# A language-model block on one core: low-rank rows split into bf16 parts at two places of an iteration, a reordered prelude, and a GpSimd share of 640 in place of 512

### What is the reference?

```python
h = base_weight[x] + einsum('bsr,rd->bsd', lora_A[x], lora_B) * 2.0      # rank 8
n = layernorm(h)
q, k, v = n @ Wq.T, n @ Wk.T, n @ Wv.T                                  # 8 heads of 32
o = causal_linear_attention(q, k, v); z = cumsum(k, axis=1)
o = o / maximum(abs(sum(q * z, -1)), 1.0)
h = h + (rmsnorm(o) * norm_w).reshape(...) @ Wo.T

x = act_qdq(layernorm(h))                    # round(x / s) * s, s = max|x| / 32767
up, gate = act_qdq(x @ qdq4(w_up).T), act_qdq(x @ qdq4(w_gate).T)
sig = clip(round(sigmoid(gate) * 65536), 0, 65535) / 65536
silu = act_qdq(gate * sig)
h = h + act_qdq(silu * up) @ qdq4(w_down).T
```

### Which lines change?

The rows of a group of four tiles are split in two steps. `part_rows` (top part, and the remainder) stays where `part_lora` was, `part_lora_rest` (the other two parts) comes at the end of the iteration; in iteration 1 both come late. GpSimd may fetch the next rows once the remainder is made. In the prelude the rows of the first tile are split alone, the other three in iteration -1. ScalarE takes over three fills and the bf16 copies of `lora_b`; the factor 2 of the low-rank term moves into the addition that makes h. The weights' maxima are taken one by one as each load lands, with that of Wo and that of norm_w apart in place of that of their product, and the scale of Wo is the product of two powers; the scaling of Wo, its parts and the factors for reading back come later. The causal mask is made in iteration -1, and the gathers have another order. GpSimd's share of the silu product is 640 of 1536 in all 16 halves, and its copy of the gate has a buffer of its own.

```diff
...
         u16 = [w[:].rearrange("p k n -> p (k n)").bitcast(I16) for w in (gate_hi, gate_lo)]
 
-        SHARE = HALF // 3
-        share_gate = gate_hi[:].rearrange("p k n -> p (k n)").bitcast(F32)[:, 0:SHARE]
+        SHARE = 5 * HALF // 12
+        share_gate = sb("share_gate", [P, SHARE])[:]
 
...
          INVERSE) = (scales[:, n:n + 1] for n in range(14))
 
-        EXP = scales[:, 14:18].bitcast(I32)
-        TO_F16, FROM_F16 = scales[:, 18:21], scales[:, 21:24]
-        TO_F16_ATTN, FROM_F16_ATTN = scales[:, 24:28], scales[:, 28:32]
-        Q, K, V, O = range(4)
+        EXP = scales[:, 14:19].bitcast(I32)
+        TO_F16, FROM_F16 = scales[:, 19:22], scales[:, 22:25]
+        TO_F16_ATTN, FROM_F16_ATTN = scales[:, 25:30], scales[:, 30:35]
...
                 if not fixed(n) or n:
                     hold_on_idx(pool)
-                    pool.wait_ge(lora_parted, n)
+                    pool.wait_ge(lora_rest_ready, n)
                 pool.tensor_copy(lora_slot[:].unsqueeze(2), idx_by_slot[:, :, at(n, 1)]).then_inc(lora_slots_ready, 1)
...
             pool.wait_ge(idx_ready, 1)
             lora_slots(0)
+            pool.tensor_copy(idx_slot[:].unsqueeze(2), idx_by_slot[:, :, 0:1]).then_inc(slot_ready, GT)
             pool.wait_ge(lora_slots_ready, 1)
-            gather_lora(range(GT))
-            pool.tensor_copy(idx_slot[:].unsqueeze(2), idx_by_slot[:, :, 0:1]).then_inc(slot_ready, GT)
+            gather_lora([0])
             pool.wait_ge(slot_ready, GT)
             gather(0)
+            gather_lora((1, 2, 3))
             gather(1)
-            constants()
 
             def iteration(g, u):
                 fetch = due(g, u) and due(g, u + GT)
...
                     pool.tensor_tensor(rstd[:, (u + 1) % 2, norms], vareps[:, (u + 1) % 2, norms],
                                        minus_half[:, norms], ALU.pow).then_inc(rstd_ready, 1)
                 if fixed(g) and GT * g + u == 0:
-                    gather_lora((2, 3))
+                    gather_lora((0, 1, 2))
                     gather(3)
-                if fetch:
+                elif fixed(g) and GT * g + u == 1:
+                    gather_lora([3])
+                    gather(0)
+                    gather(1)
+                elif fetch:
                     gather(u)
                 next_rows = u == 1 and due(g, 0) and due(g, 2 * GT)
                 c = u - 2
...
                     pool.tensor_tensor(onorm[:, c % 2], sumsq[:, c % 2], minus_half[:], ALU.pow
                                        ).then_inc(onorm_ready, 1)
                 if fixed(g) and GT * g + u == -1:
+                    causal_mask()
                     gather(2)
                     lora_slots(1)
                     pool.wait_ge(lora_slots_ready, 2)
-                    gather_lora((0, 1))
                 if u > 0 and due(g, 0) and due(g, 2 * GT):
...
-            for c in range(HALVES - 1):
+            for c in range(HALVES):
 
...
-            act.wait_ge(consts_ready, 1)
-
-            def high_weights():
+            act.wait_ge(lora_b_loaded, 16)
+            copy(lora_b_stack[0:32, :], top_half(lora_b2[0:32, :])).then_inc(lora_b_ready, 1)
+            for cleared, value in ((state, 0.0), (state_new, 0.0), (v_ring, 1.0)):
+                flat = cleared.rearrange("p a b c -> p (a b c)")
+                copy(flat, ones[:, 0:1].to_broadcast([P, flat.shape[1]]), value).then_inc(rings_cleared, 1)
+            for n, rows in ((1, slice(32, 64)), (3, slice(64, 96))):
+                act.wait_ge(lora_b_rest, n)
+                copy(lora_b_stack[rows, :], top_half(lora_b2[rows, :])).then_inc(lora_b_ready, 1)
+
+            def high_weights(which):
                 act.wait_ge(attn_scales_ready, 1)
-                for n in range(4):
+                for n in which:
+                    if n == O:
+                        act.wait_ge(wo_normed_ready, 1)
+                        act.wait_ge(attn_scales_ready, 2)
                     copy(attn_w_part(n, 0), attn_w_full(n), TO_F16_ATTN[:, n:n + 1]).then_inc(attn_w_hi, 1)
 
             def two_blocks(bank, k=0):
...
 
             def iteration(g, u):
                 if fixed(g) and GT * g + u == -1:
-                    high_weights()
+                    high_weights(ATTN_W_ORDER[:3])
+                    act.wait_ge(rings_cleared, 3)
                 for n in weights_due(GT * g + u - 1 if fixed(g) else None):
...
 
+                    if fixed(g) and GT * g + u == 0:
+                        act.wait_ge(attn_scales_ready, 2)
                     tile_wait(act, kv_done, g, c)
...
+                if fixed(g) and GT * g + u == 0:
+                    high_weights(ATTN_W_ORDER[3:])
                 c = u - 4
...
 
-            def part_lora(n):
-
-                tiles = at(n * GT, GT)
-                for u in range(GT):
-                    dve.wait_ge(lora_gathered[u], n * 16 + 16)
-                rest_top = top_half(lora_rest.rearrange("p t r -> p (t r)")).rearrange("p (t r) -> p t r", t=GT)
+            def part_rows(n, rows, rest_ready):
+
+                tiles = at(n * GT + rows.start, rows.stop - rows.start)
+                top, rest = lora_top[:, rows], lora_rest[:, rows]
                 hold_on_idx(dve)
-                dve.tensor_copy(lora_stack[:, tiles, :, 0], copies(lora_top))
+                dve.tensor_copy(lora_stack[:, tiles, :, 0], copies(top))
                 if not fixed(n) or n:
                     dve.wait_ge(lora_parted, n)
-                dve.tensor_tensor(lora_rest, lora_ring, lora_top, ALU.subtract
-                                  ).then_inc(lora_rest_ready, 1)
-                dve.wait_ge(lora_rest_ready, n + 1)
+                dve.tensor_tensor(rest, lora_ring[:, rows], top, ALU.subtract).then_inc(rest_ready, 1)
+
+            def part_rest(n, rows, rest_ready, done):
+
+                tiles = at(n * GT + rows.start, rows.stop - rows.start)
+                rest = lora_rest[:, rows]
+                rest_top = top_half(lora_rest.rearrange("p t r -> p (t r)")).rearrange(
+                    "p (t r) -> p t r", t=GT)[:, rows]
+                dve.wait_ge(rest_ready, n + 1)
                 hold_on_idx(dve)
                 dve.tensor_copy(lora_stack[:, tiles, :, 1], copies(rest_top))
-                dve.tensor_tensor(lora_stack[:, tiles, :, 2], copies(lora_rest), copies(rest_top), ALU.subtract
-                                  ).then_inc(lora_parted, 1)
-
-            def scale_lora_b():
-                dve.wait_ge(lora_b_loaded, 16)
-                link(dve.tensor_scalar(lora_b2[0:96, :], lora_b2[0:96, :], LORA_SCALING, None, ALU.mult))
-                dve.tensor_copy(lora_b_stack[0:32, :], top_half(lora_b2[0:32, :]))
-                for rows in (slice(32, 64), slice(64, 96)):
-                    link(dve.tensor_tensor(lora_b2[rows, :], lora_b2[rows, :], top_half(lora_b2[rows, :]),
-                                           ALU.subtract))
-                link(dve.tensor_copy(lora_b_stack[32:64, :], top_half(lora_b2[32:64, :])))
-                link(dve.tensor_tensor(lora_b2[64:96, :], lora_b2[64:96, :], top_half(lora_b2[64:96, :]),
-                                       ALU.subtract))
-                dve.tensor_copy(lora_b_stack[64:96, :], top_half(lora_b2[64:96, :])).then_inc(lora_b_ready, 1)
+                dve.tensor_tensor(lora_stack[:, tiles, :, 2], copies(rest), copies(rest_top), ALU.subtract
+                                  ).then_inc(done, 1)
+
+            def part_first_row():
+                dve.wait_ge(lora_gathered[0], 16)
+                part_rows(0, slice(0, 1), first_rest_ready)
+                part_rest(0, slice(0, 1), first_rest_ready, first_row_parted)
+
+            def part_lora(n):
+                first = 1 if fixed(n) and n == 0 else 0
+                for u in range(first, GT):
+                    dve.wait_ge(lora_gathered[u], n * 16 + 16)
+                part_rows(n, slice(first, GT), lora_rest_ready)
+
+            def part_lora_rest(n):
+                part_rest(n, slice(1 if fixed(n) and n == 0 else 0, GT), lora_rest_ready, lora_parted)
+
+            def largest_weight(n):
+                dve.wait_ge(attn_w_loaded[n], 16)
+                dve.tensor_reduce(maxima[:, n:n + 1], attn_nat[:, n], AX.XY, ALU.max, apply_absolute_value=True)
 
             dve.wait_ge(x_loaded, 16)
             dve.tensor_copy(idx_rows, idx_raw).then_inc(idx_rows_ready, 1)
             dve.wait_ge(idx_turned, 1)
             dve.tensor_copy(idx[:].rearrange("p (c b g) -> p b g c", c=2, b=B),
                             turn_bank[:, 0:TILES].rearrange("p (b g c) -> p b g c", b=B, c=2)).then_inc(idx_ready, 1)
-            for cleared, value in ((state, 0.0), (state_new, 0.0), (v_ring, 1.0)):
-                dve.memset(cleared, value).then_inc(rings_cleared, 1)
-
-
-            scale_lora_b()
-            for n in range(3):
-                dve.wait_ge(attn_w_loaded[n], 16)
```

(154 more changed lines are left out.)

### What does the profiler show before the change?

How to read it: one execution, slowest core, us unless ns; L and a number is a source line. 1 busy time by engine, 2 the same in 40 slices (tenths; PEclk the granted TensorE clock), 3 DMA queues, 4 the chain that set the end, 5 groups by cost and what they waited for, 6 DMA issues and landing times.

```text
span 571.4 us, 12108 instructions
## 1 busy us (share of the span) xinstructions
PE 522.9 (92%) x3943; PEld 347.3 (61%) x3943; DVE 430.2 (75%) x854; ACT 376.7 (66%) x730; POOL 217.1 (38%) x259
## 2 busy tenths in 40 slices
PE   3689999999999998998689999999998999899997
PEld 2367787778787887886434444443333444368886
DVE  7668888888888888887534555699998999925542
ACT  1446666767676766554446566899993977599770
POOL 6566677777776775444200000255551000000000
PEclk9999999999999999999989999999999999999999
DMA  3511111111111110100000000000000000023533
GB/s 101 176 39 39 31 38 30 38 37 37 37 37 28 37 37 31 30 20 20 18 2 0 1 0 0 1 0 0 0 0 1 1 0 0 0 75 111 171 125 108
DMA packets 18993, 20.86 MB, mean 37 GB/s; under 512 B 2704, under 2 KB 17680, under 8 KB 18960
## 3 DMA queue, kind: packets, MB, share of 16 engines
q1 hardware_dynamic: 16160, 16.01, 8.5%
q0 software_dynamic: 2560, 4.33, 3.1%
q10 hardware_dynamic: 240, 0.10, 0.1%
HBM read 12.04 MB, written 8.39 MB: 36 GB/s over the span
## 4 chain that ended last, share of the span: by engine, by line
PE 63%; DVE 15%; issue 10%; POOL 7%; ACT 4%; DVEq 1%; DMA 0%; POOLq 0%; ACTq 0%
PE side_ps L1632 7%; PE scores_ps L1566 3%; PE scores_ps L1700 3%; PE scores_ps L1705 3%; PE scores_ps L1701 3%; PE side_ps L1700 3%; PE side_ps L1701 3%; PE side_ps L1705 3%; POOL big L675 3%; PE side_ps L1677 2%; PE side_ps L1526 2%; PE side_ps L1584 2%; PE side_ps L1789 2%; PE side_ps L1617 2%; PE side_ps L1788 2%
## 5 line engine op out<-in xcount | busy, mean ns | idle before, releaser
L681 ACT ACTIVATE big<-side_ps 32x66 f32<-32x66 f32 (+4 forms) x265 | 81.1, 320 | 58.7 <-PE side_ps L1584 15.6
L681 ACT ACTIVATE quant<-big,scales 128x1536 int16<-128x1536 f32 (+3 forms) x52 | 75.7, 1464 | 13.2 <-DVE scales L980 13.2
L643 POOL TENSOR_TENSOR onorm<-sumsq,minus_half 128x8 f32<-128x8 f32 x32 | 53.3, 1667 | 32.6 <-DVE sumsq L1250 32.6
L1632 PE MATMUL side_ps<-big 128*128 128x33 f32 x512 | 59.8, 272 | 0.0
L1632 PEld LDWEIGHTS side_ps<-big 128*128 128x128 f32 x512 | 59.7, 192 | 0.0
L1329 DVE TENSOR_REDUCE absmax<-big 128x1 f32<-128x1536 f32 (+1 forms) x32 | 55.9, 1749 | 2.5 <-DVE big L1389 1.6
L681 ACT ACTIVATE big<-side_ps,scales 128x256 f32<-128x256 f32 x96 | 38.6, 472 | 26.4 <-PE side_ps L1526 25.7
L1216 DVE TENSOR_TENSOR big<-scores_ps,xregion 128x512 f32<-128x512 f32 x64 | 43.6, 682 | 0.6 <-PE scores_ps L1566 0.6
L668 POOL TENSOR_SCALAR gate_hi<-quant 128x512 f32<-128x512 int16 x15 | 9.3, 618 | 81.2 <-ACT quant L681 79.0
L1700 PE MATMUL scores_ps<-xregion,up_hi 128*128 (+1 forms) x96 | 36.5, 380 | 3.6 <-DVE up_absmax L1336 2.3
L1700 PE MATMUL side_ps<-xregion,up_hi 128*128 (+1 forms) x96 | 36.5, 380 | 2.8 <-DVE up_absmax L1336 2.8
(11 more groups left out here) (187 smaller groups left out, 1399.9 us busy)
## 6 DMA issues: line engine op xcount, KB each, us to landing
h_kept<-big SPq DMA_DIRECT2D x32, 128.0 KB
xregion<-h_kept SPq DMA_DIRECT2D x8, 512.0 KB, 4.0
out_h<-xregion SPq DMA_DIRECT2D x16, 256.0 KB, 2.3
xregion<-in_L_ffn_w_up SPq DMA_DIRECT2D x1, 768.0 KB, 5.2
xregion<-in_L_ffn_w_gate SPq DMA_DIRECT2D x1, 768.0 KB, 7.1
xregion<-in_L_ffn_w_down SPq DMA_DIRECT2D x1, 768.0 KB, 8.8
big<-in_L_tok_lora_A,lora_slot POOLq DMA_INDIRECT x32, 2.4
big<-in_L_tok_base_weight,idx_slot POOLq DMA_INDIRECT x32, 2.8
```

The costliest lines, as they stand in the source:

```text
L643: pool.tensor_tensor(onorm[:, c % 2], sumsq[:, c % 2], minus_half[:], ALU.pow).then_inc(onorm_ready, 1)
L681: return act.activation(dst, src, ACT.Copy, scale=scale)
L1632: last = pe.matmul(lo_bank[:, h * DV:(h + 1) * DV], probs[:, c % 2, h % HG, h // HG], v_ring[:, c % GT, h], start=False, stop=(h == H - 1) ...
```

### How fast was the old version?

| what | value |
|---|---|
| time, median of 3 runs (lowest to highest) | 573.71 us (572.27 to 574.28) |
| profiled execution: its time, its span | 573.21 us, 571.4 us |
| mean granted TensorE clock | 0.996 |
| busy over the span: TensorE, VectorE, ScalarE, GpSimd | 92%, 75%, 66%, 38% |
| busy in 0 to 20 us (of 20.00): TensorE, VectorE, ScalarE, GpSimd | 7.25, 14.77, 4.75, 12.21 us |
| busy in 64 to 290 us (of 226.00) | 210.46, 189.03, 143.39, 137.79 us |
| busy in 370 to 430 us (of 60.00) | 54.85, 58.87, 58.97, 32.57 us |
| ScalarE in the silu pass: starts of four successive makings of gate integers | 385.68, 389.99, 394.30, 398.60 us |
| GpSimd in the silu pass, of one half: copy, clip, multiply | 0.62, 0.61, 1.28 us |

### What happened to the run time?

Faster: a run takes 0.68% less time than it did.

The changed kernel took 568.87 us (median of 9 runs, 567.01 to 570.57) beside 572.27 us (571.63 to 574.28) for the kernel before, a ratio of 0.9932 with a 95% interval of 0.9917 to 0.9946. The means are 3.9 us apart, the medians 3.4 us. Timed once more beside the kernel before, with four runs, it gave 0.9901 (0.9863 to 0.9938). The profiled execution took 568.78 us.

A forecast was written before the change was run, and what follows sets the result against it. VectorE was taken to bound the prelude and silu pass, TensorE most pipeline iterations, waiting for VectorE at u = 1. Terms 3.5 + 1.8 + 1.6 = 6.9 us, less 0.7 us, gave 567.5 us, range 564.5 to 570.8 us.

The forecast's parts named there:

- the range: Whole kernel: predicted time between 564.5 and 570.8 us; faster by over 0.3% was given 0.90.
- the places: Three places touched: the prelude, the pipeline iteration with u = 1, and the silu pass.
- the largest term, the reordered prelude: Prelude before the first normalised tile: fills, scaling and splits leave VectorE's path, for a gain of 3.5 us.
- collisions: Tiles 0 and 1: VectorE's postponed work collides with them, so 0.7 us is taken off the sum.
- The postponed work before the second tile: Before the first projection: three rows' parts and the factors for reading back are new there, about 1.5 us.
- the term of the sum: Prelude: its entry in the forecast's sum, 3.5 us gained.
- The split: Pipeline, u = 1: second step of 0.54 us leaves the path in six later groups, 0.3 us gained each, 1.8 us.
- The silu pass: Silu pass, VectorE the limit: 128 elements fewer bring each half from 4.46 to 4.33 us; 1.6 us net.
- the 0.3 us given back at the end: Last half of the silu pass: VectorE must wait for GpSimd's clip and product, losing 0.3 us.
- The count of fourteen halves: Silu pass: about 0.13 us saved per half was counted over 14 halves.
- the 1.9 us of the sum: Silu pass: gain over 14 halves before 0.3 us is given back in the last half.

### Why the direction was right and the gain too large

The forecast was 6.2 us less, to 567.5 us; measured were 568.87 us, 0.68% less (0.54 to 0.83%), which is 3.9 us of 572.27 us. The direction, the range and the places were right. The time came nearer to the forecast than the gain did, by luck: the kernel before took 573.71 us where the forecast starts, and 572.27 us beside the changed one. The step that failed is the largest term, the reordered prelude.

**Main cause of the outcome.** The traces give the change two steady gains, 2.4 us from the later second split step and 1.0 us from the larger GpSimd share, together as much as the medians differ. Of the reordered prelude, which started 4.75 us earlier and was 3.4 us ahead at the third tile, little reached the steady state: at tile 4 (the fifth) the changed kernel was 0.8 us behind the kernel before in one trace and 0.8 us ahead in another, and with prelude and fill alone changed it was 1.1 us ahead. The lead went to 1.74 us of VectorE work moved into the fill, which cost about 1.0 us, and to falls of TensorE's clock to half while the pipeline filled, which cost 2.9 us in the first of the two traces and 1.45 us in the other. The kernel before had lost 1.74 us to such a fall in its gate pass. The changed kernel's two runs with a mean clock of 0.999 took 567.01 and 566.15 us, 4.6 and 5.3 us below the fastest run of the kernel before beside each.

**The prelude was to give 3.5 us, less 0.7 us for collisions; 0.8 us more to 1.1 us less was measured at tile 4.** The forecast was that VectorE's own work held the first tile and that fills, scaling and splits taken off it would bring the tile forward. That much is right: the sum of the first tile came at 10.76 us in place of 15.51 us. The postponed work before the second tile was put at 1.5 us and cost 1.5 us (6.55 us from tile 0 to tile 1 became 8.08 us), so at tile 2 the kernel was 3.4 us ahead, close to the term of the sum. What was mis-sized is the next 10 us. With prelude and fill alone changed, the lead was 4.45 us at tile 0, 2.83 us at tile 2, 1.50 us at tile 3, 1.11 us at tile 4 and 0.99 us at the last tile. One part of the loss follows from one line of the diff, the first maxima of the MLP weights in iteration 1 in place of iteration 0. In the kernel before, this reduction stood in a gap. The timeline of VectorE and GpSimd there:

```profile
24.57 1.74 DVE L1074 TENSOR_REDUCE big<-xregion 128x48 f32<-128x1536 f32 x1
...
28.15 0.95 POOL L581 DMA_INDIRECT big<-in_L_tok_base_weight,idx_slot  x1 [0.30 <-issue]
...
29.45 0.57 POOL L621 TENSOR_TENSOR rstd<-vareps,minus_half 128x1 f32<-128x1 f32 x1 [0.15 <-POOL idx_slot L614]
```

VectorE could not go on to the next tile before GpSimd had issued four gathers and made `rstd`, so 1.74 us there cost nearly nothing. In the changed kernel four gathers run from 21.10 to 25.88 us, and the reduction comes after them, at 27.95 us, between the tile's normalisation and its low part; the chain of waits shows it with 1.67 us. What it costs is seen best at full clock. A variant with matmuls added that nobody reads had its third tile at the same moment as the kernel before and full clock from there on. In it TensorE stood 0.81 us waiting for the low part behind the reduction, and from GpSimd's `rstd` to the sum of tile 4 it took 12.26 us, against 11.27 us before, 1.0 us more. That this is the reduction is read from the chain and the wait; no run had it back in its old place. At the very end of iteration 1 it was no better placed. Tile 4 came at 39.55 us at full clock, as the next mask and the next sum waited behind it in VectorE's queue, and VectorE first stood 0.78 us for low-rank rows that GpSimd had asked for at 27.07 us only.

The other part is the clock. From the matmul that follows this wait to the sum of tile 4 the changed kernel took 11.25 us in one trace and 9.80 us in another, and the variant with the added matmuls, at full clock, 8.35 us. So the falls cost 2.9 and 1.45 us, and the sum had no term for them. At full clock tile 4 would have come at about 38.5 us, 2.2 us ahead of the kernel before; that is an estimate from 30.14 and 8.35 us. By it the fill costs 1.2 us of the 3.4 us at full clock, where the forecast had 0.7 us off for VectorE's postponed work and GpSimd's gathers. No trace has this order of work with full clock all the way, and whole runs do not confirm the estimate: with prelude and fill alone changed, the two runs with a mean clock of 0.997 were 0.8 us faster than those of the kernel before.

**The split was to give 1.8 us; it gave 2.4.** The forecast was that of 0.54 us moved in a group about 0.3 would be gained, as the iteration's end has little slack. The slack was there: with this part alone, the interval at the group's start fell from 8.3 to 7.7 us in three groups, 0.6 us each, no less than the 0.54 us that were moved, and by 0.1 to 0.4 us in the three others. In the changed kernel the moved step ran from 125.77 us, and the first operation of the next iteration followed it at 126.08 us, where in the kernel before the one of that place had itself waited 0.18 us for GpSimd.

**The silu pass was to give 1.6 us; it gave 1.0.** With the 0.6 us too little of the split, this cancels in the sum, by luck. The size per half was right (4.46 to 4.33 us; 0.13 forecast), and so was the 0.3 us given back at the end (0.35, VectorE waiting 0.85 us for GpSimd's product where a shorter product had saved part of it). The count of fourteen halves was wrong, and fourteen times 0.13 is 1.8 us, not the 1.9 us of the sum. Of the fifteen intervals between VectorE's products ten became shorter (nine from 4.46 to 4.33 us, one from 4.98 to 4.83); the first four (4.05, 4.47, 5.61 and 4.47 us before, 4.06, 4.52, 5.56 and 4.45 after) and the last (4.16 and 4.17) did not move, so something else than VectorE's product sets them. Ten times 0.13 is 1.3 us, and less 0.35 us it is 1.0 us.

**The clock.** In the changed kernel the granted clock is 0.50 (1.2 GHz) from 30 to 36 us; TensorE had been busy for 0.44 of the 2 us from 26 to 28 us before that. In a second trace of the same kernel it is back at full by 34 us. With the maxima moved to the end of iteration 1 it did not fall there, though TensorE was busy for the same 0.44 us. The Trainium skill, "TensorE: Matmul & The Clock Gate", Part 1, says that the number of slow matmuls at a kernel's start varies from run to run of the same kernel. The two traces vary in the same way at a later place, with 6.8 and 3.4 us at half between 28 and 37 us. The section Terms of that page of the Trainium skill puts the penalty at the throttled time times one less the ratio, which for 6.8 us at half is an estimate of 3.4 us. The traces show less, 2.9 us at tile 4, and the measurement decides; for the first 0.6 us of that stretch TensorE stood waiting for VectorE. Whether the new order of the prelude makes the fall likelier is open: three of five traces with it had one between 28 and 37 us, none of three without it, and the added matmuls did not settle it.

**What stays open in the timing.** The parts alone gave ratios of 0.9990, 0.9991 and 0.9978, each to about 0.0018, which adds up to 0.4%, 2.4 us, and not to the 4.5 us of the traces. For the split alone 2.4 us lie outside the interval of its ratio. Its runs had a lower mean clock (0.977 to 0.992) than nearly all of the kernel before, and its profiled trace shows falls around 275 and 500 us. Whether that is the reason was not tested, and a mean clock is a weak witness, as the last section shows.

### What carries over to other kernels?

An early start is worth what is left of it at the first tile in steady state. Follow the lead tile by tile, compare only traces whose clock is the same in the stretch, and for each operation that moves to a later iteration look up what it used to hide behind; work hidden behind another engine's wait is free only there. To move work out of an engine's critical stretch into the same iteration's end is worth all of it when that end has slack, and with loops it is counted in each pass. When a balance between two engines is shifted, count the intervals that ran at the slower one's pace in the trace, not those in the code.

### What did the runs show of the hardware?

The clock's falls of some 3 to 7 us at half speed came between 28 and 37 us, between 275 and 294 us, near 500 us and at the end, not all in each execution, and moved stretches that no edit touched by 0.9 to 1.7 us. A difference of 0.2% between two medians of ten runs says little here, while the stretches of the MLP passes, where no fall struck them, repeated to 0.05 us.

And the granted clock of the profile did not show every slow stretch. In the kernel before it reads 1.00 from 20 to 24 us, where the chain of waits has matmuls of 512 columns 0.43 us apart, and at 32 us they are 0.22 us apart:

```profile
20.46 0.43 PE side_ps L1522
...
32.10 0.22 PE side_ps L1521
```

The clock records of that trace begin only at 24.2 us; in the eight traces they begin between 8 and 24 us, and ahead of them the profile reads full clock. So a mean clock counts the slow start of some executions and not of others. With prelude and fill alone changed, three runs with a mean clock of 0.980 or 0.981 took 570.81 to 571.15 us, no longer than the two with 0.997 (570.82 and 570.97 us). The kernel before took 571.88 to 574.09 us in its eight runs with 0.993 beside them.
